# A two-layer decoder on eight cores: when the first value rows are weighed, and the order of one turn on ScalarE and GpSimd

**Trace summary.** One profiled execution on the slowest core, in us unless ns is written; L12 is line 12 of the kernel. 1 busy time (PEld: TensorE's weight loads), 2 busy tenths in 40 slices (PEclk: granted clock), 3 DMA queues, 4 the chain that ended last, 5 costly groups with the idle time before them and its releaser, 6 DMA issues.

```text
span 411.9 us, 7804 instructions; the slowest of 8 cores (407.6 to 411.9 us)
## 1 busy us (share of the span) xinstructions
PE 393.6 (96%) x2896; PEld 287.1 (70%) x2896; DVE 292.2 (71%) x767; ACT 246.3 (60%) x592; POOL 99.0 (24%) x173
## 2 busy tenths in 40 slices
PE   7999999999999999999999998999999899999984
PEld 5965657566666665655667787888988778777763
DVE  3677779777687887876672565778887977786274
ACT  4255487566766757487564474666867756467351
POOL 1115001030010200001901243244347335311032
PEclk9999999999999999999999999999999989999998
DMA  7961000031000000235500445000002003000100
GB/s 182 281 223 53 1 2 2 3 87 28 2 0 2 2 2 0 61 95 173 196 19 2 140 124 141 2 0 2 0 2 65 13 0 109 2 0 25 41 0 26
DMA packets 10939, 21.70 MB, mean 53 GB/s; under 512 B 2070, under 2 KB 6100, under 8 KB 10260
## 3 DMA queue, kind: packets, MB, share of 16 engines
q1 hardware_dynamic: 10900, 21.19, 17.8%
HBM read 19.01 MB, written 1.54 MB: 50 GB/s over the span
## 4 chain that ended last, share of the span: by engine, by line
PE 74%; DVE 9%; ACT 5%; DMA 4%; SPq 3%; POOL 3%; issue 1%; POOLq 0%; DVEq 0%
PE a_ps_o L876 16%; PE a_ps_s L781 15%; PE a_ps_s L854 12%; PE t_ps_w L1482 5%; PE t_ps_c L1504 5%; PE t_ps_a L267 4%; SPq L753 3%; DMA k_ident<-in_ident 2%; PE a_ps_s L315 2%; PE t_ps_c L1550 1%; PE t_ps_h L1530 1%; PE l_ps L2170 1%; DMA k_vw<-d_rows 1%; PE t_ps_w L1491 1%; ACT a_probs L975 1%
## 5 line engine op out<-in xcount | busy, mean ns | idle before, releaser
L975 ACT ACTIVATE a_probs<-a_probs,a_negmax 128x1024 f32<-128x1024 f32 (+7 forms) x128 | 97.9, 766 | 63.0 <-DVE a_negmax L1035 62.3
L1035 DVE CUSTOM_DVE_ANT_0 a_probs<-a_ps_s,a_hide 128x1024 f32<-128x1024 f32 (+7 forms) x128 | 88.7, 753 | 13.0 <-PE a_ps_s L854 12.9
L876 PE MATMUL a_ps_o<-a_probs,a_v_s 128*32 128x512 f32 (+3 forms) x768 | 70.8, 491 | 0.9 <-DVE a_v_s L1049 0.9
L854 PE MATMUL a_ps_s<-a_qs,a_ks 64*128 64x512 f32 (+3 forms) x576 | 59.4, 351 | 1.0 <-DVE a_negmax L1035 0.5
L854 PEld LDWEIGHTS a_ps_s<-a_qs,a_ks 64*128 64x128 f32 x576 | 46.3, 185 | 19.5 <-issue 14.6
L876 PEld LDWEIGHTS a_ps_o<-a_probs,a_v_s 128*32 128x32 f32 x768 | 20.2, 109 | 32.0 <-issue 27.2
L1669 ACT ACTIVATE t_pr<-t_ps_w,t_mx 128x78 f32<-128x78 f32 x128 | 28.6, 370 | 4.1 <-DVE t_mx L1798 4.1
L267 PE MATMUL t_ps_a<-k_wc,t_heads 128*128 128x256 f32 x128 | 30.2, 382 | 0.0
L1504 PE MATMUL t_ps_c<-k_vw,t_pt 128*128 128x256 f32 (+1 forms) x120 | 28.2, 392 | 1.5 <-DMA k_vw<-d_rows 1.5
L1504 PEld LDWEIGHTS t_ps_c<-k_vw,t_pt 128*128 128x128 f32 (+1 forms) x120 | 23.8, 199 | 5.9 <-issue 2.1
L2003 POOL TENSOR_TENSOR t_pr<-t_pr,t_rsm 128x624 f32<-128x624 f32 x16 | 19.3, 1229 | 30.2 <-DVE t_rsm L1808 30.2
(11 more groups left out here) (256 smaller groups left out, 791.8 us busy)
## 6 DMA issues: line engine op xcount, KB each, us to landing
x_wkv<-in_wkv SPq DMA_DIRECT2D x3, 768.0 KB, 6.7
a_w<-in_a_w SPq DMA_DIRECT2D x8, 256.0 KB, 6.3
x_wkv<-in_w_t SPq DMA_DIRECT2D x2, 1024.0 KB, 11.4
d_rows<-x_rows SPq DMA_DIRECT2D x4, 312.0 KB
a_xt<-in_xt SPq DMA_DIRECT2D x4, 256.0 KB, 5.8
a_wv<-in_a_wv SPq DMA_DIRECT2D x4, 256.0 KB, 6.8
x_wq_t<-in_wq_t SPq DMA_DIRECT2D x1, 1024.0 KB, 7.1
x_wout<-in_wout SPq DMA_DIRECT2D x1, 1024.0 KB, 11.0
```

The costliest lines, as they stand in the source:

```text
L854: mm = pe.matmul(ps_s[:, h, at:at + hi - lo], ks[rows, m % 2, a, keys], qs[m % 2][rows, b, lo:hi], start=(a, b) == (0, 0), stop=a == 1)
L876: mm = pe.matmul(ps_o[rows, lo:hi], v_s[:, i % 2, k, rows], probs[:, i % 2, c // 2, at:at + hi - lo], start=j == 0, stop=last)
L975: nc.scalar.activation(probs[:, i % 2, h, lo:lo + n], probs[:, i % 2, h, lo:lo + n], ACT.Exp, bias=negmax[:, m % 2, j, h:h + 1], scale=-1. ...
L1035: nc.vector.tensor_tensor_reduce(probs[:, i % 2, h, lo:lo + n], ps_s[:, h, lo:lo + n], hide[:, 0:n], -DH ** -0.5, 3.4e38, ALU.add, ALU.min ...
```

**Starting point.**

- time, median of 3 runs: 414.73 us (413.67 to 415.06)
- profiled execution: time, span of its slowest core (core 0): 413.66 us, 411.9 us
- busy on core 0: TensorE, VectorE, ScalarE, GpSimd: 96%, 71%, 60%, 24%
- granted TensorE clock, core 0: 327 to 331, 331 to 333, 333 to 335, 335 to 337.2 us: 0.93, 0.50, 0.78, 1.00

**Reference program.**

```python
x = _layernorm(x + _L0_attn_ref(x, ...))                 # x1
x = _layernorm(x + _L0_xattn_ref(x, ctx_768, ...))       # x2
x = _layernorm(x + _L0_ffn_ref(x, w1, w2))               # x3

def _L0_xattn_ref(x, context, mask, ...):                # 16 heads of 64
    x = layer_norm(x, g_norm)
    q, k, v = x @ Wq, *split(context @ Wkv)              # and one null key and value
    attn = softmax(q @ k.T)                              # 78 columns for each head
    return layer_norm((attn @ v) @ Wout, g_out)

def _L0_ffn_ref(x, w1, w2):                              # 8-bit rounding of inputs and hidden values
    return bitlinear(gelu(bitlinear(x, w1)), w2)
```

**Patch.** The first weighing waits for the four stores and the first read only, and for the two other reads ahead of its fifth block. In turn 7, ScalarE copies the turned x2 between the second and the third group of exponentials instead of behind the third, and GpSimd takes the root for x3 before the two multiplications that normalise the probabilities instead of behind them. The number of instructions of every kind stays the same, but for the waits.

```diff
@@ Folding0
+    EARLY = H0 // 2 * J0 // P
@@ move_rows
-        couples, whole, early = NP0 // self.COUPLE, W0 // P, H0 // 2 * J0 // P
+        couples, whole, early = NP0 // self.COUPLE, W0 // P, self.EARLY
...
+    def first_rows_moved(self, pe):
+        pe.wait_ge(self.moved, 16 * (NP0 // self.COUPLE + 1))
@@ weigh, on TensorE
                 if n == 0:
-                    start.rows_moved(pe)
+                    start.first_rows_moved(pe)
...
                 for i, (c, w) in enumerate(BLK):
+                    if n == 0 and i == start.EARLY:
+                        start.rows_moved(pe)
@@ ScalarE
-            def exponentials(n, t):
+            def exponentials(n, t, start=0, stop=NW):
-                for i, (ps, cols, h, heads) in enumerate(pieces()):
+                for i, (ps, cols, h, heads) in list(enumerate(pieces()))[start:stop]:
@@ turn of ScalarE
                 at(turned_hidden, FORWARD)
-                at(exponentials, SCORE)
-                at(turned_x2, HIDDEN)
+                if u == NT - 1:
+                    at(exponentials, SCORE, 0, 2)
+                    at(turned_x2, HIDDEN)
+                    at(exponentials, SCORE, 2, NW)
+                else:
+                    at(exponentials, SCORE)
+                    at(turned_x2, HIDDEN)
                 at(hidden_values, HIDDEN)
@@ turn of GpSimd
+                if u == NT - 1:
+                    at(rstd_of, FORWARD, X3N)
                 at(normalise, SCORE, 0)
                 at(normalise, SCORE, 1)
-                at(rstd_of, FORWARD, X3N)
+                if u != NT - 1:
+                    at(rstd_of, FORWARD, X3N)
```

**Estimate beforehand.** TensorE was taken to bound both places; gains at the first weighing and the turn without projection bring the slowest core from 411.9 to about 409 us, so 414.73 becomes 412.0 us, range 410.7 to 413.6.

**After the run.**

| | before | after |
|---|---|---|
| time, median of 3 | 414.73 us (413.67 to 415.06) | 410.34 us (409.61 to 469.29) |
| profiled execution: time, span of the slowest core | 413.66, 411.9 us (core 0) | 410.34, 408.5 us (core 5) |
| spans of the cores | 407.6 to 411.9, mean 410.0 | 406.2 to 408.5, mean 407.1 |

Executions of either kernel in which a die ran slow are left out of the ratios: here one of the three of after, 469.29 us, with one die at a mean clock of 0.81 to 0.84.

What follows compares the result with a forecast made beforehand.

Steps and rivals of the forecast that it cites:

- First weighing: TensorE's wait for the last value rows vanishes: 1.5 us back on core 0, 1.8 and 1.7 on cores 3 and 5.
- Copy of x2: Turn without projection: ScalarE copies x2 before five more exponentials, so the hidden matmuls begin 1.1 us earlier.
- Root of x3: Turn without projection: VectorE is released from its 2.52 us wait, but its next result isn't needed until 339.3: nothing gained.
- Half clock behind the stand: Turn without projection, core 0 alone: 1.15 us over 20 matmuls, which a shorter stand may avoid; half counted.
- Sum: Whole kernel: cores 3 and 5 lose 2.8 to 2.9 us, core 0 2.6 to 3.7; slowest core about 409.
- The strongest way to the other side: Later joins with VectorE and ScalarE take gains back; slowest core draws another half-clock stretch, 1.15 us: 415.9 us.

**Why the prediction was too small.**

The change is worth 4.4 us in the medians (414.73 to 410.34; ratio 0.989), and the main cause is that TensorE, which bounds this part of the kernel, lost two stands (idle stretches) whose removal nothing behind took back in these executions. On the mean of the eight cores of the profiled executions the first weighing gave 1.21 us and turn 7, the turn without projection, gave 1.74: 1.39 by the copy of x2 and the root of x3 together, and 0.35 by the half clock that two cores had there before and none has after. The two places are all but 0.02 of the 2.97 us by which the mean span fell. The forecast was 412.0 us, 2.7 less, with 410.7 as its lower end, and the measured time lies below that.

- **First weighing, forecast 1.5 to 1.8 us on the cores that waited longest: right.** The stretch from the landing of the first read to the first matmul went from 5.84, 6.23 and 6.16 us (cores 0, 3, 5) to 4.20, 4.34 and 4.30, that is by 1.64 to 1.89, about 0.15 more than the wait that the profile names. The ninth matmul didn't wait, as forecast: the 20 matmuls last 4.48 us, on core 6 alone 4.60.
- **Copy of x2, forecast 1.1 us by itself: the start of the hidden matmuls did move by 1.14 us, but the copy alone carries none of it to the end.** With only the copy moved, turn 7 kept its 10.13 us, from the turning of x2 to the first score product of the next turn: TensorE then waited for x3 (0.53 us, at its weight load), for the hidden values (0.51) and for the low parts of the queries (0.18), all made by VectorE behind the late root. The 1.1 us of the sum came true only because the root was moved too, for which the prediction had no reason: that was luck.
- **Root of x3, forecast "nothing": the step of the prediction that failed.** GpSimd makes this factor for the layer norm that gives x3, and VectorE waits for it. The prediction asked whether the quantised hidden values were late and read the answer on core 0, where they were ready at 337.38 and wanted at 339.3:

```profile
336.69 0.69 DVE L1865 TENSOR_SCALAR t_hq<-t_hid 128x1024 bf16<-128x1024 f32 x1
...
339.33 0.61 PE L1540 MATMUL t_ps_h<-k_ident_b,t_hq 128*128 128x128 bf16 x8
```

  But TensorE was late there by the half clock. On core 5, at full clock, they were ready at 337.98 and wanted at 338.25, and the next operand that VectorE makes, the low parts of the queries that the scores read, was ready at 338.87, with the scores at 338.92: no slack at all. With the root alone moved the turn was 0.25 us shorter, with the copy alone no shorter, with both 1.39 (10.13 to 8.74 on every core at full clock). So the sum had 1.1 for 1.39.
- **Half clock behind the stand, forecast as an accident of core 0, 1.15 us counted half: mis-sized, and in two ways.** Core 2 had it too (5.29 us for the weighing of turn 7). It costs the turn 1.36 to 1.43 us (11.49 and 11.56 against 10.13), since the hidden matmuls run slowly as well (1.53 us against 1.04). And it depends on the stand: with 1.9 to 2.3 us left in place between the turning of x2 and the hidden matmuls, 9 of 24 cores had it (2 of the kernel before, 3 with the first weighing alone changed, 4 with the root alone moved); with the copy moved forward, none of 32. How many cores draw it in one execution is chance; that the change removes it is a lasting part of the gain.
- **Sum, forecast cores 3 and 5 at 408.3, the slowest at about 409, the time at 412.0: too small by its terms, and the rest is scatter.** From 411.9 to 409 is 2.9 us, which gives 411.8 and not 412.0. With the measured terms in their place, core 0 falls by 4.46 us and cores 3 and 5 by 3.3, so the slowest is at about 407.9 and the time at about 410.8 (an estimate from the stretches of these cores). On core 0 most of the difference is the half clock, counted half; on cores 3 and 5 it is the root (0.3 us) and the weighing (0.15). The span of the slowest core was 408.5, as the first read landed 0.8 us later on core 5 than before, and the two profiled executions differ by 3.3 us and not by 4.4, since the profiled one of before was the fastest of its three, 1.1 us under their median.

The strongest way to the other side that the prediction named was gains taken back at later joins, and one more stretch at half clock. In these executions neither came. A stretch at a lower clock did come when the change was measured again, beside its parts, but at 0.81 and not at 0.50: there the same change gave 2.2 us instead of 4.4 (ratio 0.9948, 0.9930 to 0.9966). Its first weighing alone gave nothing that can be told from zero (ratio 0.9993, 0.9970 to 1.0016): the stretch up to the weighing was 4.54 us against 5.03 and 5.40 in two kernels on that chip that wait for all the rows, but the one behind it was 74.80 against 73.49 and 73.72, at a clock of 0.81 on all eight cores. Whether this clock follows from the missing stand stays open. For it: on that chip 16 of 16 cores had it behind the weighing with the wait taken out, and of 16 cores with the wait in the kernel two, one of which hadn't stood either. Against it: with the whole change in the first comparison no core had it, and on the chip where it came it also came at places that the change doesn't touch. A kernel that tested it, with a stand of 0.4 to 0.9 us put back inside the weighing, ran where the cores that can be read had no clock of 0.81 at all; its mean span was 0.9 us below that of the kernel with the two moves of turn 7 alone, so there the first weighing did pay.

**What to carry to other kernels.**

Where a turn ends in a join, follow every engine's order up to the last operand of the next product, and read the slack on a core at full clock. Two chains that end within 0.25 us of each other must be shortened together: here the moves gave 0 and 0.25 us one at a time and 1.39 together. A stand of 1.6 to 2 us on a busy TensorE is to be priced with the clock that may follow it, and a gain of a microsecond from closing a stand is to be measured on more than one chip.

**What the runs showed of the hardware.**

**Half clock after a short stand.** Core 0 of the kernel before, windows of one microsecond, the clock third from the end:

```profile
329.00:330.00 1.00, 0.00 (x0) 0.00 (x0) 0.96 (x4) 1.00 (x5) 0.00 (x0) 1.00 0.08 16
330.00:331.00 1.00, 0.94 (x4) 0.41 (x5) 0.96 (x3) 0.98 (x1) 0.41 (x1) 0.73 0.00 0
331.00:332.00 1.00, 1.00 (x4) 0.82 (x3) 0.38 (x2) 0.67 (x2) 1.00 (x2) 0.50 0.00 0
332.00:333.00 1.00, 1.00 (x4) 0.82 (x3) 0.00 (x0) 0.74 (x1) 1.00 (x2) 0.50 0.00 0
333.00:334.00 1.00, 1.00 (x4) 0.77 (x4) 0.06 (x1) 0.00 (x0) 0.72 (x3) 0.57 0.00 0
334.00:335.00 1.00, 1.00 (x7) 0.87 (x6) 1.00 (x2) 0.00 (x0) 0.00 (x0) 1.00 0.00 0
```

The granted clock falls to 0.50, the lower of the two levels (1.2 GHz), after TensorE has stood for 1.6 us, and stays there for about 3 us of full work. Core 5 stood as long and kept 1.00. Nor did the half clock follow the stands of 1.5 to 1.8 us that cores 0, 3 and 5 had before the first weighing, so the length of a stand alone doesn't decide it.

**A clock of 0.81.** The same window of core 4 on one chip, first with the whole change, then with only the copy moved, where TensorE had stood before the first weighing:

```profile
256.00:264.00 8.00, 8.00 (x40) 7.08 (x39) 4.03 (x13) 3.26 (x11) 2.85 (x6) 0.81 0.07 26
264.00:272.00 8.00, 7.91 (x35) 6.40 (x35) 5.42 (x19) 5.49 (x17) 3.51 (x5) 0.85 0.01 2
```

```profile
256.00:264.00 8.00, 7.89 (x44) 6.97 (x43) 3.98 (x15) 2.50 (x7) 3.07 (x9) 1.00 0.10 33
264.00:272.00 8.00, 7.77 (x39) 6.38 (x39) 5.72 (x19) 6.21 (x19) 4.10 (x6) 1.00 0.01 2
```

0.81 lies between the two levels. Cores enter it and leave it together, in some places all four of a die and in others only two: with the first weighing alone changed, cores 4 to 7 show it from 256 to 272 us, within two microseconds of each other, but with the root alone moved only cores 2 and 3 of their die (cores 1 and 2 of that run):

```profile
256.00:260.00 4.00, 3.87 (x18) 3.46 (x19) 1.16 (x6) 0.60 (x1) 1.83 (x4) 1.00 0.27 73
```

```profile
256.00:260.00 4.00, 4.00 (x17) 3.40 (x16) 0.53 (x2) 0.60 (x1) 1.08 (x3) 0.81 0.22 66
```

On that chip it also came where the change does nothing: between 177 and 185 us on cores 0 to 3 with each of the four kernels. Over the executions that enter the ratios there, the mean clock of the cores was 0.984 with the first weighing alone changed, 0.988 before and 0.991 with the copy alone.

The Trainium skill, "TensorE: Matmul & The Clock Gate", section "Seeing it yourself", describes a peak-current limiter that takes a whole die to 13/16 (81.2%) of the clock, and says that it holds while the load lasts. The level agrees with these rows. The whole die agrees in some places and not in others, as the two cores above show. The duration doesn't agree: behind the first weighing the clock came back to 1.00 after 5 to 16 us with TensorE as busy as before, and in the profiled executions of the first comparison no core showed 0.81 at all. The longest stretches were on cores 4 to 7 of the chip that ran both moves of turn 7, up to 60 us (core 6, 58 to 118 us, with the stand put back inside the weighing), and even these ended ahead of the load. The measurement decides: here it came in episodes of 2 to 60 us that differ from chip to chip and from core to core.
